# A graph layer on one core: the groups of extra edges at consecutive rounds of the woven stage

### What does this kernel compute?

```python
h = _layer_norm(x, gamma, beta)
summed = segment_sum(h[src], dst)
mean = summed / maximum(segment_sum(1, dst), 1)
out = relu(mean @ W_l.T + b_l + h @ W_r.T) + x
result = _layernorm(x + out)
```

### What was edited?

In the plan before, groups have their GATHER stage in rounds 4 to 102 with six rounds left out: 9, 19, 42, 52, 71 and 81. The change computes this plan, keeps the round of the last group (102), and gives the others the rounds right before it, in the same order: rounds 10 to 102, one group in each. No group comes earlier than in the plan before; those up to round 8 come six rounds later, those after the last gap where they were. What a group or a step computes is unchanged.

```diff
--- before.py
+++ after.py
@@ -107,13 +107,16 @@
                 blocks = min(math.ceil(end / SLOPES[kind - 1]), C)
                 rows = PER_BLOCK * blocks + MARGIN
                 found.append((blocks, kind, j, rows // GROUP if rows < N - GROUP else NG - 1))
-        windows, q = [], GATHER - 1
+        plan, q = [], GATHER - 1
         for at, (blocks, kind, j, ready) in enumerate(sorted(found)):
             q += 1
             while (GROUP_ROUNDS[groups_for(blocks) - 1] >= q - GATHER + INDEX - 1
                    or first_step(q) < min(ready + 3, NG)):
                 q += 1
-            windows.append(Window(at, NW, kind, j, q - GATHER, ready, blocks))
+            plan.append((q, kind, j, ready, blocks))
+        windows, last = [], plan[-1][0]
+        for at, (q, kind, j, ready, blocks) in enumerate(plan):
+            windows.append(Window(at, NW, kind, j, last - (NW - 1 - at) - GATHER, ready, blocks))
         return windows
 
     WINDOWS = planned()
```

### Where does the old version spend its time?

One profiled execution on the slowest core, in us unless ns is written; L12 is line 12 of the kernel. 1 busy time (PEld: TensorE's weight loads), 2 busy tenths in 40 slices (PEclk: granted clock), 3 DMA queues, 4 the chain that ended last, 5 costly groups with the idle time before them and its releaser, 6 DMA issues.

```text
span 1677.0 us, 30184 instructions
## 1 busy us (share of the span) xinstructions
PE 1617.5 (96%) x7894; PEld 1322.4 (79%) x7894; DVE 1568.8 (94%) x4200; ACT 1251.8 (75%) x2071; POOL 1059.5 (63%) x1184
## 2 busy tenths in 40 slices
PE   5999999999999999999999999999999999999984
PEld 3788878878888888878887888888888878888863
DVE  7899999999999999999999999999999999999984
ACT  3687777777877778787787777878777787777852
POOL 0577677776777777776777777777767772223242
PEclk9999999999999999999999999999999999999987
DMA  3578878878888888888889888888888887778662
GB/s 129 157 237 257 247 221 265 264 239 266 255 269 255 247 249 260 255 255 273 249 241 285 254 250 253 256 264 259 254 262 258 256 253 259 269 250 269 233 216 72
DMA packets 147557, 409.14 MB, mean 244 GB/s; under 512 B 47601, under 2 KB 47979, under 8 KB 147382
## 3 DMA queue, kind: packets, MB, share of 16 engines
q1 hardware_dynamic: 99556, 311.65, 56.2%
q0 software_dynamic: 46768, 95.52, 22.5%
q10 hardware_dynamic: 1058, 0.01, 0.0%
HBM read 181.64 MB, written 231.22 MB: 246 GB/s over the span
## 4 chain that ended last, share of the span: by engine, by line
PE 85%; DVE 9%; ACT 3%; issue 3%; DMA 0%; POOLq 0%; DVEq 0%; SPq 0%; ACTq 0%
PE pR L1355 10%; PE pR L1358 10%; PE pR L1354 10%; PE pT L1426 10%; PE pL L1358 9%; PE pL L1355 9%; PE pL L1354 9%; PE pA L1354 5%; PE pA L1355 5%; PE pA L1358 5%; PE pA L1426 2%; DVE z_T_lo L754 2%; DVE y_rows L739 1%; DVE xst_bn L750 1%; DVE z_src L879 1%
## 5 line engine op out<-in xcount | busy, mean ns | idle before, releaser
L506 POOL DMA_INDIRECT dense_edges<-rec_stage x504 | 610.0, 1210 | 212.1 <-issue 143.1
L1169 ACT ACTIVATE z_rows<-x_rows,xst_rs_nm 128x511 f32<-128x511 f32 x392 | 296.8, 805 | 103.0 <-DVE xst_rs_nm L721 103.0
L1354 PE MATMUL pL<-ws_hi,z_T_hi 128*128 128x512 f32 x784 | 319.4, 407 | 4.7 <-DVE ws_lo L692 4.7
L1354 PE MATMUL pR<-ws_hi,z_T_hi 128*128 128x512 f32 x784 | 318.0, 406 | 0.0
L1355 PE MATMUL pL<-ws_lo,z_T_hi 128*128 128x512 f32 x784 | 312.0, 398 | 0.0
L1355 PE MATMUL pR<-ws_lo,z_T_hi 128*128 128x512 f32 x784 | 310.6, 396 | 0.0
L1169 ACT ACTIVATE out_rows<-y_rows,yst_rs_nm 128x512 f32<-128x512 f32 x392 | 297.0, 809 | 0.0
L745 DVE BATCH_NORM_STATS2 yst_bn<-y_rows 128x6 f32<-128x512 f32 x392 | 270.7, 691 | 6.8
L1185 ACT ACTIVATE z_T_hi<-pT 128x1024 fp32r<-128x1024 f32 x196 | 200.1, 1021 | 96.1 <-PE pT L1426 95.5
L750 DVE BATCH_NORM_STATS2 xst_bn<-x_rows 128x6 f32<-128x512 f32 x392 | 264.3, 674 | 1.1 <-issue 1.1
L754 DVE TENSOR_TENSOR z_T_lo<-pT,z_T_hi 128x1024 fp32r<-128x1024 f32 x196 | 237.6, 1212 | 13.2 <-ACT z_T_hi L1185 13.2
(11 more groups left out here) (174 smaller groups left out, 2800.8 us busy)
## 6 DMA issues: line engine op xcount, KB each, us to landing
pass_b_sums<-sums SPq DMA_DIRECT2D x196, 514.0 KB
x_rows<-in_x SPq DMA_DIRECT2D x196, 512.0 KB
result<-out_rows SPq DMA_DIRECT2D x196, 512.0 KB
dense_edges<-rec_stage POOLq DMA_INDIRECT x504
src_rows<-in_x,edge_idx POOLq DMA_INDIRECT x104, 6.0
dst_rows<-in_x,edge_idx POOLq DMA_INDIRECT x93, 4.6
dst_sums<-pass_b_sums,edge_idx POOLq DMA_INDIRECT x93, 5.4
result<-outa_rows,node_idx POOLq DMA_INDIRECT x93
```

The source lines that it names most:

```text
L506: pool.indirect_dma_start(out=dense[:, :], out_offset=bass.IndirectOffsetOnAxis(ap=STG[:, u, j, 3:4], axis=0), in_=STG[:, u, j, 0:3], in_o ...
L1169: return a.activation(to, rows, ACT.Identity, bias=st[4][:, slot, t:t + 1], scale=st[3][:, slot, t:t + 1])
L1354: m_.matmul(bank, chunk(hi, k), w_hi[:, k, :], start=start and k == K_ORDER[0], stop=False)
```

### How fast was the old version?

| what | value |
|---|---|
| time, median of 3 runs | 1677.12 us |
| profiled execution, its time / its span | 1678.85 us / 1677.0 us |
| TensorE (PE) busy | 1617.5 us, 96% of the span |
| VectorE (DVE) busy | 1568.8 us, 94% |
| ScalarE (ACT) busy | 1251.8 us, 75% |
| GpSimd (POOL) busy | 1059.5 us, 63% |
| chain that ended last | PE 85%, DVE 9%, ACT 3%, issue 3% |
| PE waits for `z_src` of DVE before its transposes (L1426) | 16.3 us in 19 waits, the longest 3.1 us |
| PE, start of the `z_src` transposes of the first two groups | at 118.23 us and 134.39 us, no idle time before them |
| PE / DVE busy from 56 to 73 us, rounds without a group's product | 17.00 us / 14.68 us of 17 |
| PE / DVE busy from 138 to 154 us, every round with a group | 16.00 us / 15.49 us of 16 |

### Faster or slower?

Faster: a run takes 0.51% less time than it did.

The kernel with the change takes 1667.73 us (median of 5 runs, 1667.51 to 1670.13) against 1677.12 us (median of 5, 1675.52 to 1678.43) before: a ratio of 0.9949, 95% interval 0.9938 to 0.9959, so 6.9 to 10.4 us less.

A forecast was written before the change was run, and what follows sets the result against it. The prediction took TensorE to bound the woven stage, with VectorE close behind. Removing six restarts of about 1.11 us gave 1677.1 - 6.6 = 1670.5 us, nothing taken off for transfers; range 1668.7 to 1673.4 us.

The forecast's parts named there:

- the groups' work and the tail stay the same: Whole kernel: work of the 93 groups is unchanged, and so is the tail, since the last group keeps its round.
- the gain comes from restarts of the sequence: Woven stage: the change removes six restarts after gaps, 6.5 us by PE busy time or 6.7 us by the timeline.
- TensorE, having no group's product in an empty round, comes to the next group before VectorE has made `z_src`: Group after an empty round: TensorE is through sooner and reaches the `z_src` transposes early, waiting 0.79 us there.
- a restart costs TensorE its two waits: Each of six restarts: TensorE waits 0.79 us for `z_src`, then 0.32 us for `z_rows`, 1.11 us together.
- the new beginning behind the six empty rounds costs nothing: First group, at round 10 instead of 4: no idle time expected before its transposes, because no older group loads VectorE.
- empty rounds keep TensorE busy: Front of the kernel: the six empty rounds keep TensorE full, as the rounds there already do.
- the way to a slower kernel: At 11 groups with two extra edges, VectorE lacks catch-up gaps: 12.2 us, giving 1682.7 us; chance of slower by over 0.2% 0.03.

### Why the kernel got faster, and by more than forecast

The main cause: in the kernel before, six rounds in the middle of the woven stage had no group on TensorE. Such an empty round took TensorE 12.97 us instead of 16.16, while VectorE still had to finish the group before it and begin the group after it. So in the next round, a restart of the sequence of groups, VectorE was late with `z_src` (the group's scaled differences, which TensorE transposes), and through ScalarE with `z_rows` (the normalised rows of the next step), and that round took 17.87 us instead of 16.16. The change moves the six empty rounds ahead of the first group, where VectorE has no group's work, and every round with a group then takes its usual time. The six losses make 10.3 us, of which 9.5 us arrive in the sum of rounds 1 to 95 (1524.59 to 1515.06 us, a round being counted from the start of its first `z_rows` transposes to that of the next round's); the times agree (1677.12 to 1667.73 us, ratio 0.9949, 6.9 to 10.4 us less). With the six empty rounds left in place and only three VectorE instructions in each cut from 512 to 64 columns, 1.4 us less work, the restart rounds fell to 16.5 to 16.7 us and rounds 1 to 95 together got 8.2 us shorter, most of the gain. Where the other 0.7 us of the 10.3 went is shown only in part: 0.4 us of it lie in the rounds of groups with more work on VectorE.

Point by point:

- That the groups' work and the tail stay the same, and that the gain comes from restarts of the sequence: right. The part of the kernel behind rounds 1 to 95 took 93.8 us before and 93.9 after, and with three of the six restarts put back the kernel lost 5.1 us again in its rounds, 1.71 us for each.
- That TensorE, having no group's product in an empty round, comes to the next group before VectorE has made `z_src`: right. When TensorE had a further product to do in each empty round, the wait vanished, and of 16.5 us of added matmuls 10.5 us cost nothing.
- That a restart costs TensorE its two waits, 0.79 us for `z_src` and 0.32 for `z_rows`, 1.11 us in all, and six of them 6.6 us: this is the step that failed, by its size. It took the printed idle times for the loss. They were read rightly, and the waits of the six restarts add up to 6.7 us. But the round of a restart was 1.71 us longer than an undisturbed one. The idle times left out the overlap of neighbouring matmuls that is lost at each of the two waits (0.17 us each) and the transposes of `z_rows`, which took 1.27 us and not 1.04 with their second tile late: 0.6 us that the profile counts as busy. This also shows in TensorE's busy time in rounds 1 to 95, which fell by 2.8 us for the same work, from 1515.4 to 1512.6: 6 x 0.6 = 3.6 us less at the restarts, and some 0.8 us more elsewhere. (The busy time of the whole kernel fell by 5.2 us; nearly all the rest of that lies ahead of round 1, where the granted clock was low at another place.) Six times 1.71 would have given 1677.1 - 10.3 = 1666.8 us, which is 0.9 us below the measured time. The 9.5 us that rounds 1 to 95 really got shorter give 1667.6.
- That the new beginning behind the six empty rounds costs nothing: right, the first group's round took 16.14 us, and the empty rounds ahead of it 12.94 to 12.97. But empty rounds keep TensorE busy only while no older group is in work. With the empty rounds in three pairs inside the stage, the round of the restart cost nothing extra either, yet the second empty round of each pair took 13.9 instead of 12.96 us: work of an older group in VectorE and ScalarE makes the short round after a group wait as well.
- That without gaps to catch up VectorE would fall behind at the 11 groups with two extra edges, by 1.11 us each: this, the way to a slower kernel, did not happen. TensorE does wait for `z_src` at such groups, but by 0.15 to 0.36 us, eight times in rounds 1 to 95, and it did so eight times before as well (0.15 to 0.59 us). The rounds with more work on VectorE stay at or below 17.0 us in both kernels. Counting those of 16.3 us and more, restarts left out, their excess over 16.17 us is 9.4 us before and 9.8 us after. The longest of the eight waits after:

```profile
1398.87 0.66 PE L1429 MATMUL pA<-ident,z_src 128*128 128x128 f32 x4 [0.36 <-DVE z_src L882]
```

One part of the difference of the profiled spans is not shown to be the change's. The profiled execution of the kernel before is at the end of its round 0 at 58.57 us, that of the kernel after at 56.89; 1.12 us of this are round 0 itself, where the granted clock was lower before (last section). With the 9.5 us of rounds 1 to 95 this makes the spans differ by 11.2 us, more than the medians, which differ by 9.4.

### What carries over to other kernels?

When small jobs are woven into a steady loop, an empty place between them can cost time: the leading engine goes through it faster, and the engine that works one stage behind does not. Put the empty places together where no older job is in work, here ahead of the first, and check the stage's other engines for what they still carry. Price a wait from the start of one matmul to that of the next against the same place in an undisturbed round, not by the idle time that is printed beside it; the loss was 1.71 us here and the idle time 1.11.

### What did the runs show of the hardware?

At the start of the kernel the granted clock falls at a place that differs between the executions. TensorE waits twice for the weights' low parts, 1.7 us until 37.97 and 3.0 us until 42.66 us before, and as long, until 37.41 and 42.10 us, after. The granted clock goes to 0.50 (1.2 of 2.4 GHz): after, the stretch from 38 to 40 us, in which the second wait begins, already shows 0.72; before, that wait passes at 1.00, and the stretch in which it ends shows 0.86. Before, and then after, by stretches (length, PE busy, ..., granted clock, DMA share, GB/s):

```profile
40.00:42.00 2.00, 0.00 (x0) 0.00 (x0) 1.86 (x8) 0.74 (x2) 0.00 (x0) 1.00 0.00 0
42.00:44.00 2.00, 0.94 (x3) 0.50 (x4) 1.97 (x5) 0.07 (x1) 0.00 (x0) 0.86 0.00 0
44.00:46.00 2.00, 2.00 (x7) 1.12 (x8) 1.46 (x5) 1.52 (x2) 0.00 (x0) 0.50 0.00 0
46.00:48.00 2.00, 2.00 (x9) 2.00 (x10) 0.15 (x1) 0.07 (x1) 0.47 (x3) 0.50 0.00 0
48.00:50.00 2.00, 2.00 (x6) 1.52 (x6) 1.02 (x1) 1.13 (x2) 1.24 (x1) 0.50 0.76 262
```

```profile
38.00:40.00 2.00, 1.10 (x5) 0.54 (x3) 1.86 (x8) 0.00 (x0) 0.00 (x0) 0.72 0.00 0
40.00:42.00 2.00, 0.00 (x0) 0.00 (x0) 1.97 (x5) 0.82 (x2) 0.00 (x0) 0.50 0.00 0
42.00:44.00 2.00, 1.90 (x4) 1.17 (x5) 1.97 (x6) 0.52 (x1) 0.00 (x0) 0.50 0.00 0
44.00:46.00 2.00, 2.00 (x10) 1.22 (x9) 1.04 (x5) 1.00 (x2) 0.00 (x0) 0.57 0.00 0
46.00:48.00 2.00, 2.00 (x13) 1.72 (x12) 0.30 (x1) 1.21 (x2) 0.47 (x3) 1.00 0.23 53
```

In the execution before, the low clock falls on 6 us of busy TensorE from 44 to 50 us, in the one after mostly on the wait and what stands right behind it, and round 0 takes 12.65 or 11.53 us. Of the six profiled executions, the three whose plan has six single empty rounds have 12.3 to 12.7 us there, the three with another plan 11.5 to 11.6 us. These are one execution each, and nothing before round 3 differs in the plans; whether it follows the plan or chance stays open. The mean granted clock of a whole run reaches from 0.985 to 0.988 for the kernel before and from 0.984 to 0.988 for the kernel after. The Trainium skill, "TensorE: Matmul & The Clock Gate", section "What's actually happening", says that the slow part at a start varies between runs of one kernel. These means vary so too, but they do not show at which place the clock was low.

Three VectorE instructions, cut from 512 to 64 columns in one of the experiments, took 0.20 to 0.21 us instead of 0.66 to 0.68.
